# First state of batch 1 scanned inside the first feed-forward block

**Profiler page.** The page is one execution under the profiler, slowest core; times in us unless marked ns, Lnnn a source line. Parts: engine busy times, 40 slices in busy tenths (PEclk is TensorE's granted clock), DMA queues, the critical chain, the costliest instruction groups (busy, mean ns, idle before and its releaser), DMA issues. The chain is left out here.

```text
span 410.3 us, 4893 instructions
## 1 busy us (share of the span) xinstructions
PE 358.4 (87%) x1402; PEld 208.4 (51%) x1402; DVE 353.7 (86%) x613; ACT 259.5 (63%) x464; POOL 248.6 (61%) x241
## 2 busy tenths in 40 slices
PE   1949989999997996868999989999898997999984
PEld 1314434443532444553455446654666665677864
DVE  5799997999999887689999999999978997555774
ACT  2466899667687576647666656466776775635671
POOL 6228988887999961349999958898931410003100
PEclk9969999999999998889999999999999999999998
DMA  6435443549042156201122285000000000000001
GB/s 172 123 143 141 152 154 110 154 130 186 25 153 103 52 144 154 70 0 53 54 100 79 78 179 128 2 0 2 0 0 1 28 0 27 0 2 0 2 0 51
DMA packets 20634, 30.26 MB, mean 74 GB/s; under 512 B 2496, under 2 KB 7424, under 8 KB 20608
## 3 DMA queue, kind: packets, MB, share of 16 engines
q1 hardware_dynamic: 20608, 29.95, 25.7%
HBM read 28.64 MB, written 1.31 MB: 73 GB/s over the span
## 5 line engine op out<-in xcount | busy, mean ns | idle before, releaser
L583 POOL TENSOR_TENSOR prod<-hs,c_all 128x512 f32<-128x512 f32 x128 | 162.3, 1293 | 29.3 <-DVE hs L1139 25.3
L1560 PE MATMUL ps<-prod,ident 128*128 128x512 f32 x256 | 122.9, 598 | 2.7 <-POOL prod L583 1.2
L776 ACT ACTIVATE ps<-delta,a_sb 128x512 f32<-128x512 f32 x124 | 84.9, 690 | 46.1 <-DVE hs L1139 45.1
L535 POOL TENSOR_TENSOR rstd<-var_eps,minus_half 128x4 f32<-128x4 f32 (+1 forms) x15 | 17.1, 1142 | 103.0 <-DVE var_eps L1005 95.9
L1139 DVE TENSOR_TENSOR_SCAN hs<-ps,state,dbu 128x512 f32<-128x512 f32 x62 | 75.8, 1265 | 1.4 <-ACT ps L776 0.7
L1139 DVE TENSOR_TENSOR_SCAN hs<-ps,dbu 128x512 f32<-128x512 f32 x64 | 74.4, 1203 | 2.8 <-ACT ps L776 2.2
L1560 PEld LDWEIGHTS ps<-prod,ident 128*128 128x128 f32 x256 | 47.0, 190 | 52.7 <-issue 32.1
L1122 DVE TENSOR_TENSOR dbu<-ps,du 128x512 f32<-128x512 f32 x94 | 61.1, 676 | 3.6 <-PE ps L1554 3.4
L1628 PE MATMUL ps<-w_sb,u 128*128 128x128 f32 x256 | 38.3, 299 | 10.1 <-DVE u L1214 10.0
L1628 PEld LDWEIGHTS ps<-w_sb,u 128*128 128x128 f32 x256 | 35.4, 209 | 21.2 <-DVE u L1214 17.4
L1554 PE MATMUL ps<-b,bsel 128*128 128x512 bf16 x64 | 24.9, 389 | 20.0 <-DVE dbu L1122 18.3
(11 more groups left out here) (153 smaller groups left out, 472.8 us busy)
## 6 DMA issues: line engine op xcount, KB each, us to landing
c_all<-bc_scratch SPq DMA_DIRECT2D x32, 512.0 KB, 3.7
b_rows<-bc_scratch SPq DMA_DIRECT2D x4, 1280.0 KB, 12.4
b_rows<-bc_scratch SPq DMA_DIRECT2D x4, 512.0 KB, 5.3
zs<-bc_scratch SPq DMA_DIRECT2D x4, 256.0 KB, 4.3
out_dram<-x_tok SPq DMA_DIRECT2D x4, 256.0 KB, 2.3
x_tok<-ttn_a_hidden_states_dram SPq DMA_DIRECT2D x2, 256.0 KB, 2.8
hs<-in_L_attn_a_conv_w_dram SPq DMA_DIRECT2D x1, 512.0 KB, 4.4
x_tok<-ttn_a_hidden_states_dram SPq DMA_DIRECT2D x1, 512.0 KB, 3.8
```

The costliest lines, as they stand in the source:

```text
L583: g.tensor_tensor(prod[:, sl, :], hs[:, sl, :], c_row, ALU.mult).then_inc(prod_ready, 1)
L776: s.activation(ps[:, DA + h, :], delta[:, b, h, c * CH:(c + 1) * CH], ACT.Exp, scale=a_sb[:, h, bass.ds(i * NPT + r, 1)]).then_inc(dA_read ...
L1560: mm(ps[:, YY + h, :], ident[:, :], prod[:, (2 * r + h) % SLOTS, :], start=is0(i) and r == 0, stop=True, skip_group_check=True).then_inc(y ...
```

**Starting point.**

| what | value |
|---|---|
| median of three runs | 412.88 us |
| profiled execution: its time, its span | 412.16 us, 410.3 us |
| busy over the span | PE 358.4 us (87%), DVE 353.7 (86%), ACT 259.5 (63%), POOL 248.6 (61%) |
| first FFN with its ends, 146 to 181 us: DVE busy in each 5 us | 3.62, 3.67, 4.60, 2.53, 3.22, 4.56, 3.92 |
| the same stretch: POOL busy in each 5 us | 4.00, 0.00, 1.38, 2.05, 0.29, 3.18, 0.78 |
| chunk 2, each 5 us from 186 to 216 | DVE 5.00 and POOL 5.00 |
| chunk 2, 226 to 236 | DVE 9.84 and POOL 10.00 of 10.00 |
| chunk 3's start, 236 to 246 | DVE 10.00 and POOL 5.69 of 10.00 |
| granted PE clock, 161 to 166 us | 0.50 |

**Reference program.**

```python
def step(h, inp):                       # the scan, over 1024 tokens
    d_t, B_t, C_t, u_t = inp
    dA = jnp.exp(d_t[..., None] * A)                         # decay
    h = dA * h + (d_t * u_t)[..., None] * B_t[:, None, :]    # drive
    y = jnp.einsum('ben,bn->be', h, C_t)
    return (h, y)
...
hidden = jnp.einsum('bsd,df->bsf', x, W1) + b1               # FFN
imag = w_imag * jnp.sin(theta + hidden * 0.1)
quantum_phase = jnp.cos(theta) * w_real + jnp.sin(theta) * w_imag
act = jax.nn.relu(hidden + quantum_phase * imag * 0.1)
out = jnp.einsum('bsf,fd->bsd', act, W2) + b2
...
x = x + mamba(_layernorm(x))
x = x + ffn(_layernorm(x))
x = x + attention(_layernorm(x))
x = x + ffn(_layernorm(x))
```

**Change tried.** Three things move. The drives of chunk 2's state 0 are made by DVE in front of the last scans of chunk 1, from a B row that PE lays ready one state earlier; the first hidden unit of the FFN waits for them, as it takes the same bank. ACT makes the decays of that state during chunk 1's state 14, into `du` of batch 0, which is in SBUF and free by then. DVE runs the two scans in the FFN's unit turn 4, and the drives of states 0 and 1 that stood after the last unit become those of state 1 alone; POOL's products stay where they were. On POOL, `delta_u(NCH + 1)`, a product of 128 x 1024 elements that chunk 3 needs, moves from behind the FFN's fourth unit to directly behind the last products of chunk 1.

```diff
@@ -95,7 +95,7 @@
     [("b3_low", 2)] + outs("z", 2) + [("z", 3, 0)],
     [("z", 3, 1), ("half_turn", 0)],
     outs("z", 3) + [("half_turned", 0), ("b3_rest", 3)],
-    [],
+    [("early_decays", 0)],
     [("b3_mid", 3)],
 ]
 
@@ -327,6 +327,7 @@
         c_stored = sem("c_stored")
         c_loaded = sem("c_loaded")
         dA_ready = sem("dA_ready")
+        early_decay = sem("early_decay")
         B_ready = sem("B_ready")
         dbu_ready = sem("dbu_ready")
         b_loaded = sem("b_loaded")
@@ -398,8 +399,14 @@
 
             return q * NST + i * NPT + r - 1 in VISITS
 
+        def is_early(q, i, r):
+
+            return (q, i, r) == (NCH, 0, 0)
+
         def decay_of(q, i, r, h):
 
+            if is_early(q, i, r):
+                return du[:, 0, h, 0:CH]
             return ahead[:, h, :] if behind_visit(q, i, r) else ps[:, DA + h, :]
 
         def row_of_b(state_n):
@@ -407,7 +414,7 @@
             if state_n in POOL_STATES:
                 return b_rows[:, POOL_STATES.index(state_n), :]
             e = EXTRA_STATES.index(state_n)
-            return zs[:, 0, 1, e * CH:(e + 1) * CH] if e < 2 else du[:, 0, 0, 0:CH]
+            return zs[:, 0, 1, e * CH:(e + 1) * CH] if e < 2 else du[:, 0, 0, CH:]
 
         def b3_full(k):
 
@@ -627,9 +634,8 @@
                 for n in range(NST):
                     products(q, n // NPT, n % NPT)
                     beside(NST * q + n)
+            delta_u(NCH + 1)
             root(ROOTS_FIRST + 1)
-            pool.wait_ge(act_ready, FC)
-            delta_u(NCH + 1)
             normalise(2)
             normalise(3)
             for m in range(2 * NST):
@@ -698,6 +704,8 @@
                     copy_out(("turn", k), [xT_of(b)[:, cols(k)]])
                 elif name == "half_turned":
                     half_turned(k)
+                elif name == "early_decays":
+                    early_decays()
                 elif name in ("x_out", "z_out"):
 
                     h = args[0]
@@ -774,7 +782,8 @@
                     if not (q == 0 and is0(i) and r == 0):
                         act.wait_ge(h_ready, k + (h - 1))
                     s.activation(ps[:, DA + h, :], delta[:, b, h, c * CH:(c + 1) * CH], ACT.Exp,
-                                 scale=a_sb[:, h, bass.ds(i * NPT + r, 1)]).then_inc(dA_ready, 1)
+                                 scale=a_sb[:, h, bass.ds(i * NPT + r, 1)])\
+                        .then_inc(dA_ready, EH + 1 if (q, i, r, h) == (NCH, 0, 1, 0) else 1)
                     if c == 0 and not (is0(i) and r == 0):
 
                         sl = (2 * r + h - 2) % SLOTS
@@ -809,6 +818,14 @@
                     ins = s.activation(xn[:, t, :], x_of(b)[:, t, :], ACT.Identity, scale=rstd[:, t:t + 1], bias=shift[:, t:t + 1])
                 if p:
                     ins.then_inc(xn_ready, 1)
+
+            def early_decays():
+
+                act.wait_ge(side_copied, DONE["dt1", NCH])
+                act.wait_ge(dbu_ready, STEPS)
+                act.wait_ge(pool_dbu_ready, pool_made(1))
+                for h in range(EH):
+                    s.activation(decay_of(NCH, 0, 0, h), delta[:, 1, h, 0:CH], ACT.Exp, scale=a_sb[:, h, 0:1]).then_inc(early_decay, 1)
 
             def last_states(q):
                 for j in range(STEPS - 2, STEPS):
@@ -919,7 +936,8 @@
                 q, n = NCH + m // NST, m % NST
                 if n == 0:
                     act.wait_ge(du_ready, q + 1)
-                decays(q, n // NPT, n % NPT)
+                if m:
+                    decays(q, n // NPT, n % NPT)
                 if m == NST:
                     last_states(q - 1)
                 if m == 0:
@@ -1132,7 +1150,10 @@
                         dve.wait_ge(pool_dbu_ready, pool_made(q) + pool_states(q).index(i * NPT + r) + 1)
                     else:
                         dve.wait_ge(dbu_ready, k + (h + 1))
-                    dve.wait_ge(dA_ready, k + (h + 1))
+                    if is_early(q, i, r):
+                        dve.wait_ge(early_decay, h + 1)
+                    else:
+                        dve.wait_ge(dA_ready, k + (h + 1))
                     if not (q == 0 and is0(i) and r < 2):
                         dve.wait_ge(prod_ready, k + (h + 1 - SLOTS))
                     initial = 0.0 if c == 0 else state[:, bass.ds(i * (2 * NPT) + (2 * r + h), 1)]
@@ -1150,7 +1171,7 @@
                     scan(q, i, r)
                 if i * NPT + r < NST - 1:
                     drive(q, i + (r + 1) // NPT, (r + 1) % NPT)
-                elif q % NCH < NCH - 1:
+                elif q < 2 * NCH - 1:
                     first_drive(q + 1)
                 if q % NCH and i * NPT + r == 1:
                     gate(q - 1)
@@ -1347,14 +1368,17 @@
                     half_normalise(1)
                 elif (n, j) == (6, 0):
                     half_norm(2)
+                elif (n, j) == (4, 1):
+                    scan(NCH, 0, 0)
                 elif (n, j) == (9, 0):
-                    first_drive(NCH)
+                    drive(NCH, 0, 1)
             ffn((0, 1), aside)
             half_norm(3)
 
             for m in range(2 * NST):
                 q, n = NCH + m // NST, m % NST
-                scan_state(q, n // NPT, n % NPT)
+                if m:
+                    scan_state(q, n // NPT, n % NPT)
                 if m == PROJECT + 1:
                     add_mamba(NCH)
                 if m == 23:
@@ -1574,7 +1598,7 @@
                     b_row(q, 0, 1)
                 if state_n < NST - 2:
                     b_row(q, i + (r + 2) // NPT, (r + 2) % NPT)
-                elif q % NCH < NCH - 1:
+                elif q % NCH < NCH - 1 or q == NCH - 1 and state_n == NST - 2:
                     pe.wait_ge(*b3_split(q + 1))
                     b_row(q + 1, 0, state_n - (NST - 2))
                 if q < NCH:
@@ -1687,7 +1711,7 @@
                     if q and n == NST - 1:
 
                         pe.wait_ge(late_w_loaded, 16 * N_LATE)
-                        pe.wait_ge(dbu_ready, STEPS * NCH)
+                        pe.wait_ge(dbu_ready, STEPS * NCH + EH)
                         up(0, 0)
                     scan_state(q, n // NPT, n % NPT)
                     beside(NST * q + n)
@@ -1707,10 +1731,9 @@
                     up(5, 0)
                 elif (n, j) == (8, 0):
                     pe.wait_ge(q_ready, 2 * FC - 1)
-                    pe.wait_ge(*b3_split(NCH))
-                    b_row(NCH, 0, 0)
+                    b_row(NCH, 0, 1)
                 elif (n, j) == (9, 0):
-                    b_row(NCH, 0, 1)
+                    b_row(NCH, 0, 2)
             ffn((0, 1), aside, EH * NCH, (2, 3))
             half_turn(2)
 
```

**Forecast.** The prediction took DVE and POOL, both saturated behind the first FFN through chunk 2, to bound the kernel. Its 2.35 us loss less the 1.9 us gain gave +0.4 us, about 413.3 us; it predicted 413.2 us, range 410.8 to 414.6.

**Effect.** The edit cost 0.59% of the run time.

| kernel | median | runs | ratio to before, 95% interval |
|---|---|---|---|
| before | 412.90 us | 16 | 1 |
| after | 415.25 us | 16 | 1.0059 (1.0041 to 1.0076) |

The change makes the kernel 2.35 us slower by the medians. The profiled execution of the kernel after took 415.38 us, with a span of 413.6 us against 410.3 before.

A forecast was written before the change was run, and what follows sets the result against it.

The forecast's parts named there:

- the moved product would hold the first subtraction 2.35 us longer: FFN's first unit: POOL's 2.35 us product, directly behind chunk 1's last products, holds DVE's subtraction until about 152.9.
- all of it reaches the end of the FFN: Gate, second norm and later units follow the held subtraction, so the FFN and POOL's chunk 2 start slip by 2.35 us.
- the scans would cost nothing in the FFN: Before the FFN's fifth unit: two scans, 2.33 us, should fit where DVE idles 3.00 us.
- the drives nothing ahead of chunk 1's last scans: End of chunk 1: early drives, 1.29 us, should cost nothing; the last scans had slack, as POOL's products run until 150.0.
- the gain in chunk 2: Chunk 2: DVE has one state less to do, 3.62 us; at most 1.9 us of it can arrive.
- 3.62 us taken off DVE: Between the FFN and chunk 2's second state: two drives (1.29 us) and two scans (2.33) leave DVE.
- at most 1.9 us could arrive: Chunk 2's last scan needs a drive POOL makes just before its last four products: earliest end 233.3, against 235.28.
- the same sum: Whole kernel: 2.35 us lost to the held subtraction less 1.9 us gained in chunk 2, giving +0.4 us.

**Why the prediction was wrong.**

The main cause of the measured outcome: POOL's product of 128 x 1024 elements, moved to directly behind the last products of chunk 1, holds DVE's first subtraction in the FFN, and with it all that follows, for 2.3 us more. Done alone, with the rest as before, this move took the kernel from 412.89 to 414.88 us, and the whole change takes it to 415.25. The early drives and scans, the change's actual content, give back nothing. With them in place and the product put back where it was, the kernel took 413.27 us, which can't be told from before.

Point by point:

- That the moved product would hold the first subtraction 2.35 us longer was right: it ended 0.55 us behind POOL's last product of chunk 1 before and 2.84 us behind it after. That all of it reaches the end of the FFN is shown by the medians alone. In the profiled executions the FFN's last norm came 1.74 us later against the end of chunk 1 (33.52 us instead of 31.78), and 4.38 us later with the product moved alone (36.16); they had different clocks there (0.50 from 161 to 166 us and 0.81 to 0.85 up to 181 before; 0.66 from 156 to 161 and 1.00 from there on after).
- That the scans would cost nothing in the FFN, and the drives nothing ahead of chunk 1's last scans, held within the noise. From the end of the first subtraction to the last norm it took 31.2 us before (150.55 to 181.78) and 30.7 after (154.49 to 185.17), with two scans more in between and as many drives, but mostly at a higher clock. With the product put back, the kernel with the early drives and scans took 413.27 us against 412.89.
- The step that failed is the gain in chunk 2. The prediction worked out that of 3.62 us taken off DVE at most 1.9 us could arrive, from how near DVE may come to POOL's last four products of the chunk, and then put this bound into the sum as what would arrive (from its own rows, 235.28 - 233.3, the bound is 2.0). What arrived is 0.05 us: from POOL's first product in chunk 2 to the gate it took 55.90 us before and 55.85 after. POOL holds the chunk. It works without a break from its first product to its last, and it has as much to do as before; it starts 3.6 us behind the FFN's last norm in both kernels, because it normalises first. DVE comes no nearer to it: the last two scans start 0.86 us behind the start of POOL's last four products before and after, and the gate 8.36 us behind those scans.
- At the start of the chunk the lost time can be seen. With state 0 scanned early, DVE makes two drives, two scans and a drive, and then needs a slot freed by POOL's first product (0.82 us idle) and the B row of state 4 (2.09 us idle). That row stands in PE's order behind the sum of the products of state 0; PE had stood 3.14 us for them, its granted clock was 0.50 from 192 to 194 us, and an estimated 1.6 of the 2.09 us are the slower clock, from PE's 4.48 us for sum, transposes and B row against 2.91 before. Even without these waits DVE would most likely have arrived no earlier, as the table shows.

The way through chunk 2 in one profiled execution of each kernel, in us. "Lead" is how long DVE starts the scans of a state ahead of POOL's products of it.

| kernel | lead at state 4 | lead at state 14 | POOL's first product to its last four | from there to the last two scans |
|---|---|---|---|---|
| before | 2.15 | 2.58 | 46.68 | 0.86 |
| after | 2.29 | 2.58 | 46.63 | 0.86 |
| before, the product moved | 2.14 | 2.58 | 46.69 | 0.85 |
| after, the product put back | 2.27 | 2.55 | 46.61 | 0.89 |
| after, the product in POOL's later idle time | 2.48 | 2.55 | 46.60 | 0.88 |
| the same, POOL's products of state 0 there too | 3.06 | 2.60 | 44.20 | 0.84 |

In the last kernel neither wait at the start is left, and DVE is 0.9 us further ahead at state 4 than in the kernel before. By state 14 this is gone: DVE stood 0.40 us for the B row of state 12, which PE lays between sums that wait for POOL's products. What did bring time there is that POOL has two products less to do behind its normalisation: from its first product to its last four it took 2.40 us less than in the kernel above it in the table, to the gate 2.44 us less, and the kernel took 410.48 us. Which of the waits ties DVE to POOL at states 11 and 14 is not shown further than this; before the scans of state 14 DVE stands 0.16 us in the kernel before as well.

With 0.05 in the place of 1.9, the same sum gives 412.9 + 2.35 - 0.05 = 415.2 us, against 415.25 measured. That it fits this closely is in part luck, since in the profiled execution only 1.7 us of the longer span lie in the FFN and chunk 2.

The Trainium skill, page "SBUF — State Buffer", section "Who interferes with whom", says that a DVE instruction with two SBUF inputs contends with a GpSimd instruction that reads SBUF; by its section "SBUF: two separate sides", whichever starts first has the shared ports for its whole length, and the other is blocked. The traces agree where both engines had two SBUF inputs: with the product put back, the first scan took its usual 1.22 us, the product, started 0.16 us behind it, 3.20 us instead of 2.35, and the second scan 3.31 us. The subtraction, once behind, stayed behind: it did not get in between two POOL instructions that followed each other without a pause, and was held for 4.40 us.

The granted clock isn't the cause of the slowdown. Of the executions whose mean clock was 0.974 or 0.975, the twelve of the kernel before took 412.1 to 413.2 us, the four with the product moved alone 414.7 to 415.1, and the four of the kernel after 414.9 to 415.4. The mean clock doesn't fix the time of a single execution, though: with the product put back, five such took 412.5 to 414.6 us.

**What to carry to other kernels.**

Where two engines are both saturated and tied together through slots and through a third engine's order, work taken off one of them brought no time here as long as the other had as much to do and started no earlier. Look at the distance between the two engines at the end of the stretch in several traces: where it stays the same (0.84 to 0.89 us in six kernels here), it is no room to gain, and a bound worked out from it is not the gain. When work is moved to an earlier place, look at moving every engine's share of it. Before a POOL instruction is put into a gap, look at what DVE has in that place: where both work in SBUF the gap may not be one, and the DVE subtraction behind a train of POOL products waited here for the whole train.

**What the runs showed of the hardware.**

- A DVE instruction that is held counts as busy. DVE's busy time is 353.7 us before and 355.7 after, for the same number of instructions; the subtraction's 4.40 us hide in it, and the longest of a group's durations shows them (0.66 us the shortest of the 32, 0.68 the median, 4.40 the longest).
- The collision isn't limited to instructions with two SBUF inputs. The ReLU of the last unit, a tensor-scalar operation with one SBUF input and an SBUF output, took 2.10 us instead of 0.49 beside the 2.35 us POOL product, and ended 0.27 us behind it; in a second kernel with the product in the same place it took 2.11 us.
- PE came back slower from standing idle behind POOL. In the three kernels with the early scans and POOL's products of state 0 behind the normalisation, PE stood 3.13 or 3.14 us at the start of chunk 2 and its granted clock then fell to 0.50 for about 3 us; in the kernel after, the sum behind it took 3.20 us, against 2.15 for the same sum at a clock of 1.00. In the two kernels where DVE scans state 0 in chunk 2, and in the one where POOL's products of state 0 come earlier, the clock was 0.99 or 1.00 over the same stretch.
- Executions of one kernel differ by several us, with the granted PE clock. In the 16 runs of the kernel after, the shortest, 412.18 us, had a mean clock of 0.988, and the longest, 417.26 us, one of 0.962; that spread is about twice what the change costs, so single profiles of two kernels are to be compared from event to event, not by their spans.
